# Issuing the loads of x from ScalarE's queue instead of SyncE's in a two-network graph kernel

## The chip, the cores and the metric

The kernel runs on one core of one Trainium2 chip. The metric is the device time of one execution in microseconds, lower is better; the time before is a median of three runs. Engines are named as the profile names them: PE (TensorE, matrix products), PEld (its weight loads), DVE (VectorE), ACT (ScalarE), POOL (GpSimd), SP (SyncE, which here only issues DMAs). A name such as SPq or ACTq stands for what the sequencer of that engine does itself: register arithmetic, waits, and issuing a DMA.

## What is computed

50,000 nodes carry 128 features each, and 12,500 edges join them. Every node goes through two residual graph networks; nodes without an incoming edge need only the dense part:

```python
h = relu(layernorm(x))
x = x + L0(h)          # messages by edge type, mean over incoming edges, 4 heads of 32 features
h = relu(layernorm(x))
x = x + L1(h)          # two relational layers, each: h @ root + bias + messages,
                       # then layernorm, scale and shift, leaky relu
```

The messages use `W = einsum(comp, weight)` over 8 bases, gathered at the source of each edge and summed at its target. The rows that this document turns on belong to the dense part, which runs over all 50,000 nodes: load x, norm, two layers with a norm each, add x, store.

## The kernel before

The dense part is cut into 100 items of 500 nodes. An item is a tile of 125 partitions with 4 nodes of 128 features each, 250 KB. Each item goes through three thirds, each a list of numbered steps. X0 to X6 take the moments of the loaded rows (DVE), their root (ACT), normalize (ACT, four instructions into `nd`), transpose (PE), relu (ACT, `fd`) and multiply by the first root matrix (PE). Y0 to Y5 are the first layer's norm: Y0 is the squares of the rows in PSUM (ACT, four `Square` instructions with a sum each, and then a root), followed by an inverse and scaling on DVE, a transpose, scale and shift on ACT, leaky relu on DVE and the second matrix. Z0 to Z6 do the same for the last norm: Z0 is its squares and root on ACT, Z1 the inverse and the scaling on DVE, Z2 the transpose, Z3 scale and shift on ACT, Z4 leaky relu on DVE, Z5 the transpose back, and Z6 adds x and writes `outr`, from which SP stores the item.

The edges take 25 groups of 500. After a start the program has four stages of 25 rounds each, and every engine goes through a round's steps by one list per stage, written out by hand (`ORDER_P`, `ORDER_A`, `ORDER_B`, `ORDER_C`). Stage P counts edges by type for the normalization (steps C) beside one dense item per round. Stage A does the first network's edge part (E, G, L) beside two items per round; the steps of the second carry a prime, so Z0 and Z0' are both in a round. Stage B does the first relational layer's messages (N, M, U) beside one item per round. Stage C does the second layer and has no dense work. In stage P a round works on item n with its Z steps, on n+1 with its Y steps and on n+2 with its X steps; the other two stages are staggered the same way.

x is loaded into `xin`, which has NX = 4 slots; item n uses slot n mod 4. `d_x[slot]` counts the arrival of a load, and the first step of the X third (the moments, line 1123) waits for it. A slot is free once Z6 has added x into `outr`; that addition counts `d_out` up. So the load of item n+4 may start when `d_out` has reached n+1.

SP issues nearly all the large DMAs in one order. In stage P a round is: seven loads of edge ids and types, each broadcast to 32 partitions (`load_count`, for the next round, lines 392 to 397), then `store_out` of the item, which waits for `d_out`, issues the load of x for item n+4 and then the store of item n. In stage A a round is: two broadcast loads (lines 415 and 416), stores of `ye` (435) and `x1e` (437), the store of `ne` for the next group (424), `store_out` of the first item (load 364, store 371), the store of `ne2` (442), the store of `fo` (445), and `store_out` of the second item. In stage B a round is: the load of `own` (452), the store of `ye` (463), the store of `fo` (466), and `store_out`. ACT and PE issue no DMA at all; POOL issues the gathers and scatters from its own queue.

Of the kernel before, what the change touches and what calls it, by code (L numbers as in the profile page):

```python
# [40 lines left out]
NI = N // GE  # L41
# [5 lines left out]
NX = 4  # L47
# [3 lines left out]
def gnn_kernel(nc, x, src, dst_ext, dst_both, et_both, et5, w0, b0, v1, comp1, root1, bias1, g1, be1,  # L51
               v2, comp2, root2, bias2, g2, be2, out):
    ctx = ExitStack()
    with ctx:
        def sb(name, shape, dt=F32):
            return ctx.enter_context(nc.sbuf_tensor(name, shape, dt))

        def sem(name):
            return ctx.enter_context(nc.semaphore(name))
# [75 lines left out]
        xin = sb("xin", [P, NX, TG, D])  # L135
# [60 lines left out]
        d_x = [sem(f"d_x{r}") for r in range(NX)]  # L196
# [5 lines left out]
        d_yn2T, d_t2, d_z2, d_back, d_out = sem("d_yn2T"), sem("d_t2"), sem("d_z2"), sem("d_back"), sem("d_out")  # L202
# [80 lines left out]
        def dense_rows(t, n):  # L283
            return t[bass.ds(n * GE, GE), :].rearrange("(p t) f -> p t f", p=P)
# [72 lines left out]
        def _(sp):  # L357
# [5 lines left out]
            def load_x(n, r):  # L363
                sp.dma_start(xin[:, r, :, :], dense_rows(x, n)).then_inc(d_x[r], 16)

            def store_out(item):
                n, _, par, _, r = item
                sp.wait_ge(d_out, n + 1)
                if type(n) is not int or n + NX < NI:
                    load_x(n + NX, r)  # L370
                sp.dma_start(dense_rows(out, n), outr[:, par, :, :]).then_inc(d_st[par], 16)

            for r in range(NX):
# [29 lines left out]
            def pass_p(i, k, q, four):  # L403
                if not is_last(i):
                    sp.wait_ge(dve_const, 1)
                    reuse(sp, cnt_hot, i)
                    load_count(i + 1, 1 - q)
                ((last, _, _),) = steps_p(i, k, q, four)
                store_out(last)
# [18 lines left out]
            def pass_a(i, k, q):  # L428
                (last, _, _), (last1, _, _) = steps_a(i, k, q)
                if type(i) is not int or i < NG - 2:  # L430
                    sp.wait_ge(dve_const, 1)
                    sp.wait_ge(cont_ready, i + 1)
                    load_edges(i + 2, q)
                sp.wait_ge(s_yn, i + 1)
                sp.dma_start(rows_of(tab2, E, i), ye[:, :, :]).then_inc(st_zs, 16)
                sp.wait_ge(t_x1[q], k + 1)
                sp.dma_start(rows_of(x1_dram, 0, i), x1e[:, :, :]).then_inc(st_x1, 16)
                if not is_last(i):
                    store_sources(*ahead(i, k, q))
                store_out(last)  # L440
                sp.wait_ge(t_norm, i + 1)
                sp.dma_start(rows_of(tab1, 0, i), ne2[:, :, :]).then_inc(st_nt, 16)
                sp.wait_ge(dve_const, 1)
                sp.wait_ge(t_h, i + 1)
                sp.dma_start(grp(own1_dram, i, GE), fo[:, :]).then_inc(st_h, 16)
                store_out(last1)
# [256 lines left out]
        def _(act):  # L703
# [3 lines left out]
            def root_of(mv, col, scale, ready, n, done):  # L707

                act.wait_ge(ready, n)
                nc.scalar.activation(mv[:, :, ROOT], mv[:, :, col], ACT.Sqrt, bias=epst[0:P, :],  # L710
                                     scale=scale).then_inc(done, 1)

            def squares(b, sq, mv, ready, n, summed, done):

                act.wait_ge(ready, n)
                for j in range(TG):
                    t = nc.scalar.activation(sq[:, j, :], b[0:P, j * D:(j + 1) * D], ACT.Square,  # L717
                                             accum_out=mv[:, j, SUM:SUM + 1])
                t.then_inc(summed, 1)
                root_of(mv, SUM, 1.0 / D, summed, n, done)  # L720

            def normalize(dst, rows, mv, ready, n, done):

                act.wait_ge(ready, 2 * n)
                for j in range(TG):
                    t = nc.scalar.activation(dst[:, j, :], rows[:, j, :], ACT.Identity,  # L726
                                             bias=mv[:, j, SHIFT:SHIFT + 1], scale=mv[:, j, INV:INV + 1])
                t.then_inc(done, 1)

            def bring(dst, src_, ready, n, done, func):  # L730

                act.wait_ge(ready, n)
                nc.scalar.activation(dst, src_, func).then_inc(done, 1)

            def affine(dst, src_, l, ready, n, done):

                act.wait_ge(ready, n)
                nc.scalar.activation(dst, src_, ACT.Identity, bias=ln[:, 2 * l + 1:2 * l + 2],  # L738
                                     scale=ln[:, 2 * l:2 * l + 1]).then_inc(done, 1)

            def dense(x_, steps):
                kind, j, sub = x_
                item = steps[sub][THIRD[kind]]
                if item is None:
                    return
                n, _, _, _, r = item
                n = n + 1
                if (kind, j) == ("X", 1):
                    root_of(mv_d, VAR, 1.0, d_var, n, d_sd)
                elif (kind, j) == ("X", 3):  # L750
                    normalize(nd, xin[:, r, :, :], mv_d, d_rs, n, d_norm)
                elif (kind, j) == ("X", 5):
                    bring(fd[:, :], D1[:, 0:GE], d_hT, n, d_h, ACT.Relu)
                elif (kind, j) == ("Y", 0):
                    squares(D1, sq_d, mv_d1, d_y, n, d_sq, d_sd1)
                elif (kind, j) == ("Y", 3):
                    affine(fd1[:, :], D2[:, 0:GE], 0, d_ynT, n, d_t)
                elif (kind, j) == ("Z", 0):
                    squares(D2, sq_d2, mv_d2, d_y2, n, d_sq2, d_sd2)
                elif (kind, j) == ("Z", 3):  # L760
                    affine(fd2[:, :], D3[:, 0:GE], 1, d_yn2T, n, d_t2)

            act.wait_ge(pool_const, 5)
            for n_, x_ in enumerate(START):
                if n_ == BARE:
                    act.wait_ge(ld_w, 16 * 19)
                dense(x_, [(None, first_items(x_), first_items(x_))] * 2)

            def pass_p(i, k, q, four):
                for x_ in ORDER_P:  # L770
                    if x_[0] in "XYZ":
                        dense(x_, steps_p(i, k, q, four))
# [16 lines left out]
            def pass_a(i, k, q):  # L789
                n = i + 1  # L790
                for x_ in ORDER_A:
                    kind, j, _ = x_
                    if kind in "XYZ":
                        dense(x_, steps_a(i, k, q))
                    elif kind == "E":
                        edges(j, ahead(i, k, q))
                    elif (kind, j) == ("G", 0):
                        squares(E1, sq_e, mv_y, s_y, n, s_sq, s_sd1)
                    elif (kind, j) == ("G", 3):
                        root_of(mv_t, VAR, 1.0, t_var, n, t_sd)  # L800
                    elif (kind, j) == ("G", 5):
                        reuse(act, st_nt, 16 * i)
                        normalize(ne2, x1e, mv_t, t_rs, n, t_norm)
                    elif (kind, j) == ("G", 7):
                        reuse(act, st_h, 16 * i)
                        bring(fo[:, :], E3[:, 0:GE], t_hT, n, t_h, ACT.Relu)
                    elif (kind, j) == ("L", 7):
                        bring(grp(coeft, i, GE).rearrange("p (t e) -> p t e", e=P),
                              hot_bank[0:48, :].bitcast(BF16).rearrange("p (t e) -> p t e", e=128)[:, 0:TG, 0:P],
                              coef_turned, n, coef_ready, ACT.Copy)  # L810
# [631 lines left out]
```

## Time and profile before

| what | before |
|---|---|
| median of three runs | 1761.52 us (1754.12 to 1762.76) |
| profiled execution | 1756.17 us |
| its span, first to last instruction | 1754.3 us |
| mean granted TensorE clock | 0.882 |
| PE busy | 1363.2 us (78%) |
| DVE busy | 1254.6 us (72%) |
| ACT busy | 946.1 us (54%) |
| POOL busy | 930.1 us (53%) |
| loads of x, all issued by SP | 100, of which 96 behind the first four |

Stage P lies at about 42 to 305 us of the span, A at 305 to 880, B at 880 to 1330, C from 1330 to the end. The busy shares are averages over these four; a stage has to be read by itself. A time in a row of the timeline is the start, in us from the span's start, and then the duration; what stands in square brackets is how long the engine sat idle before that instruction, and which instruction of which engine ended it. A row of a window gives the stretch and its length, then busy us and number of instructions of PE, PEld, DVE, ACT and POOL, then the granted clock, the DMA engines' mean busy share and GB/s. For SP, the duration of a DMA row is how long SP was occupied with issuing it, not how long the data took.

### The profile page before, as it was taken

What the parts mean: (1) busy time and instruction counts of PE and PEld (TensorE: products, weight loads), DVE (VectorE), ACT (ScalarE), POOL (GpSimd) and SP (SyncE); (2) the same over time, 40 slices, a digit from 0 to 9 for tenths busy, and PEclk for the clock granted to TensorE, in tenths of its full rate; (3) what the DMA queues carried; (4) which work ended last, traced back from release to release, by engine and by line L of the source; (5) the groups of instructions that cost most, each with busy time, mean ns of one, the idle gap of its engine ahead of it and who ended that gap; (6) DMA issues with size and microseconds to landing.
All of it is one profiled execution on the core that took longest, in us unless ns stands there. A gap on an engine that the chain in (4) does not pass through costs nothing.

```text
span 1754.3 us, 27335 instructions
## 1 busy us (share of the span) xinstructions
PE 1363.2 (78%) x6282; PEld 853.2 (49%) x6282; DVE 1254.6 (72%) x3418; ACT 946.1 (54%) x3701; POOL 930.1 (53%) x892
## 2 busy tenths in 40 slices
PE   1666677377777777777769999999995988888985
PEld 1656566366666666666634554555542333333332
DVE  5777777677888888777747878878773565656664
ACT  1666666388888888888835555555551111221111
POOL 7554544666667766766332323223203466566664
PEclk9888888588888888888879999999996899999998
DMA  4345443355555555555322323233222122222221
GB/s 107 74 92 97 88 92 79 76 149 150 152 151 153 150 152 151 150 151 150 118 75 82 99 84 99 86 91 98 85 75 71 52 60 63 63 68 67 52 68 40
DMA packets 182962, 173.73 MB, mean 99 GB/s; under 512 B 45477, under 2 KB 150416, under 8 KB 182914
## 3 DMA queue, kind: packets, MB, share of 16 engines
q1 hardware_dynamic: 136514, 140.98, 28.1%
q0 software_dynamic: 46400, 32.22, 8.7%
q8 instruction: 17, 0.28, 0.1%
q14 instruction: 31, 0.25, 0.1%
HBM read 96.00 MB, written 77.05 MB: 99 GB/s over the span
## 4 chain that ended last, share of the span: by engine, by line
PE 44%; DVE 17%; issue 12%; ACT 11%; DMA 8%; POOL 4%; SPq 3%; DVEq 1%; POOLq 0%; ACTq 0%
PE bank L1015 18%; PE bank L874 7%; PE bank L890 6%; PE bank L1018 5%; DMA et5b<-in_et 5%; PE bank L879 4%; ACT sq_d L717 3%; DMA gat<-tab,nowidx 3%; POOL out L683 2%; ACT ne L726 2%; ACT nd L726 2%; POOL gat L652 2%; DVE st_d L1123 2%; ACT fd L738 2%; PE bank L884 1%
## 5 line engine op out<-in xcount | busy, mean ns | idle before, releaser
L1015 PE MATMUL bank<-scaled,wt 128*128 128x500 f32 x800 | 427.1, 627 | 17.0 <-DVE scaled L1349 17.0
L874 PE MATMUL bank<-ident,nd 125*128 125x125 f32 x1200 | 235.4, 332 | 198.3 <-DVE nd L1144 177.4
L534 POOL DMA_INDIRECT gat<-in_x,nowidx x200 | 255.3, 1276 | 137.4 <-DVE x1e L1311 84.8
L1349 DVE TENSOR_TENSOR scaled<-fe,bank 128x500 f32<-128x500 f32 x400 | 259.6, 670 | 75.1 <-PE bank L1018 60.3
L652 POOL DMA_INDIRECT gat<-tab,nowidx x200 | 243.8, 1219 | 91.9 <-issue 47.0
L874 PEld LDWEIGHTS bank<-ident,nd 125*128 125x128 f32 x1200 | 162.8, 169 | 249.3 <-DVE nd L1144 135.4
L717 ACT ACTIVATE sq_d<-bank 125x128 bf16<-125x128 f32 x800 | 208.5, 274 | 136.4 <-PE bank L890 136.4
L726 ACT ACTIVATE nd<-xin,mv_d 125x128 f32<-125x128 f32 x400 | 163.9, 482 | 107.0 <-DVE mv_d L1139 107.0
L738 ACT ACTIVATE fd<-bank,ln 128x500 f32<-128x500 f32 x200 | 151.8, 759 | 74.6 <-PE bank L874 72.8
L1149 DVE SCALAR_TENSOR_TENSOR zd<-fd 128x500 f32<-128x500 f32 x200 | 135.0, 675 | 73.4 <-ACT fd L738 72.8
L683 POOL DMA_INDIRECT out<-x1b,nowout x100 | 121.7, 1217 | 116.0 <-issue 109.7
L1015 PEld LDWEIGHTS bank<-scaled,wt 128*128 128x128 f32 x800 | 126.4, 193 | 96.2 <-issue 74.3
L717 ACT ACTIVATE sq_e<-bank 125x128 bf16<-125x128 f32 x300 | 78.5, 277 | 164.0 <-PE bank L879 159.7
L540 POOL COPY nowidx<-sidx 125x4 int32 (+1 forms) x50 | 9.6, 192 | 295.1 <-PE bank L874 214.7
L578 POOL DMA_INDIRECT node_row<-nowrow x100 | 138.0, 1380 | 49.9 <-issue 33.6
L717 ACT ACTIVATION_READ_ACCUMULATOR sq_d<-bank 125x1 f32 x800 | 164.2, 205 | 0.0
L738 ACT ACTIVATE te<-bank,ln 128x500 f32<-128x500 f32 x75 | 57.4, 765 | 193.9 <-PE bank L874 193.9
L1018 PEld LDWEIGHTS bank<-coeft,sel 48*128 48x128 bf16 x400 | 33.6, 94 | 251.0 <-issue 248.2
L1018 PE MATMUL bank<-coeft,sel 48*128 (+1 forms) x400 | 147.8, 391 | 0.0
L1144 DVE TENSOR_TENSOR nd<-bank,mv_d 125x512 f32<-125x512 f32 x200 | 138.4, 692 | 6.9
L595 POOL DMA_INDIRECT rowsrc<-node_row,nowsrc x100 | 122.3, 1223 | 30.3 <-issue 24.2
L890 PEld LDWEIGHTS bank<-wt,zd 128*125 128x125 f32 x800 | 134.6, 237 | 5.6
(153 smaller groups left out, 2439.1 us busy)
## 6 DMA issues: line engine op xcount, KB each, us to landing
xin<-in_x SPq DMA_DIRECT2D x100, 250.0 KB
out<-outr SPq DMA_DIRECT2D x100, 250.0 KB
tab<-ne SPq DMA_DIRECT2D x50, 250.0 KB
tab<-ye SPq DMA_DIRECT2D x50, 250.0 KB
own_dram<-fo SPq DMA_DIRECT2D x50, 250.0 KB, 2.4
own<-own_dram SPq DMA_DIRECT2D x50, 250.0 KB, 5.5
dstb<-in_dst_ext SPq DMA_DIRECT2D x25, 250.5 KB, 4.4
et5b<-in_et SPq DMA_DIRECT2D x25, 250.0 KB, 8.9
```

What stands on the lines that cost most here:

```text
L534: pool.indirect_dma_start(out=gat[:, q, j, :], out_offset=None, in_=x, in_offset=bass.IndirectOffsetOnAxis(ap=nowidx[:, q, j:j + 1], axis= ...
L652: pool.indirect_dma_start(out=gat[:, q, j, :], out_offset=None, in_=tab, in_offset=bass.IndirectOffsetOnAxis(ap=nowidx[:, q, j:j + 1], axi ...
L683: pool.indirect_dma_start(out=out, out_offset=bass.IndirectOffsetOnAxis(ap=nowout[:, j:j + 1], axis=0), in_=x1b[:, q, j, :], in_offset=Non ...
L717: t = nc.scalar.activation(sq[:, j, :], b[0:P, j * D:(j + 1) * D], ACT.Square, accum_out=mv[:, j, SUM:SUM + 1])
L726: t = nc.scalar.activation(dst[:, j, :], rows[:, j, :], ACT.Identity, bias=mv[:, j, SHIFT:SHIFT + 1], scale=mv[:, j, INV:INV + 1])
L738: nc.scalar.activation(dst, src_, ACT.Identity, bias=ln[:, 2 * l + 1:2 * l + 2], scale=ln[:, 2 * l:2 * l + 1]).then_inc(done, 1)
L874: t = nc.tensor.transpose(b[:, j * P:(j + 1) * P], rows[:, j, :], ident[0:P, 0:P])
L890: t = nc.tensor.matmul(o, cols[:, e], wt[:, l, 0, :], start=False, stop=last and more is None)
L1015: nc.tensor.matmul(E1[:, 0:GE], wt[:, l, 1 + b, :], scaled[:, b % NS, :], start=(b == 0), stop=(b == B1 - 1)).then_inc(m_mm, 1)
L1018: nc.tensor.matmul(coef_bank[(b + NQ) % NQ][:, 0:GE], sel[:, l * B1 + b + NQ, :], grp(coeft, i, GE), start=True, stop=True).then_inc(m_bc, 1)
L1144: v.tensor_tensor(dst[:, :, :], rows4(b), mv[:, :, INV:INV + 1].to_broadcast([P, TG, D]), ALU.mult).then_inc(done, 1)
L1349: v.tensor_tensor(scaled[:, b % NS, :], fe[:, q, :], coef_bank[b % NQ][:, 0:GE], ALU.mult).then_inc(m_sc, 1)
```

## The change

`store_out` on SP no longer loads x. Instead ACT issues the load, at Z0, directly behind the four squares and the root of that step. For item n it waits until `d_out` has reached n, which says that item n-1 is done with its slot, and loads item n+3 into that slot. In number and size the loads are the same: items 4 to 99, that is 24 in stage P (items 1 to 24 in their Z third), 50 in stage A and 22 in stage B. The first four loads stay on SP. Nothing is changed in what DVE, PE and POOL do.

```diff
             def store_out(item):
                 n, _, par, _, r = item
                 sp.wait_ge(d_out, n + 1)
-                if type(n) is not int or n + NX < NI:
-                    load_x(n + NX, r)
                 sp.dma_start(dense_rows(out, n), outr[:, par, :, :]).then_inc(d_st[par], 16)
...
                 elif (kind, j) == ("Z", 0):
                     squares(D2, sq_d2, mv_d2, d_y2, n, d_sq2, d_sd2)
+                    n = item[0]
+                    if type(n) is not int or 0 < n <= NI - NX:
+                        ahead_ = n + (NX - 1)
+                        act.wait_ge(d_out, n)
+                        act.dma_start(xin[:, (r + NX - 1) % NX, :, :], dense_rows(x, ahead_)
+                                      ).then_inc(d_x[(r + NX - 1) % NX], 16)
```

Three places of the instruction streams follow. The rows give line, operation, destination and sources; ISA and REGISTER_ALU are register work of the sequencer. Lines are those of each kernel's own file, so ACT's 717 before is 715 after, and SP's 371 is 369.

ACT in a round of stage A, from the root of the edge rows' norm (`mv_t`, step G3) to the relu of the next edge group (`fe`, step E5). The two rows with `sq_d` are the squares of Z0' and then of Y0', each with its root behind it. Before:

```order
L710 ACTIVATE mv_t<-mv_t,epst 125x4
L717 ACTIVATE sq_d,mv_d<-bank 125x128 x4
L710 ACTIVATE mv_d<-mv_d,epst 125x4
L717 ACTIVATE sq_d,mv_d<-bank 125x128 x4
L710 ACTIVATE mv_d<-mv_d,epst 125x4
L733 ACTIVATE fe<-bank 128x500
```

The same place after:

```order
L708 ACTIVATE mv_t<-mv_t,epst 125x4
L715 ACTIVATE sq_d,mv_d<-bank 125x128 x4
L708 ACTIVATE mv_d<-mv_d,epst 125x4
L762 ISA
L762 DMA xin<-in_x 125x512
L715 ACTIVATE sq_d,mv_d<-bank 125x128 x4
L708 ACTIVATE mv_d<-mv_d,epst 125x4
L731 ACTIVATE fe<-bank 128x500
```

The load and its register work now stand between the root of Z0' and the squares of Y0'.

SP in a round of stage A, from the store of `x1e` to the store of `fo`. Before:

```order
L437 DMA x_dram<-x1e 125x4x128
L424 DMA tab<-ne 125x4x128
L364 DMA xin<-in_x 125x512
L371 DMA out<-outr 125x512
L442 DMA tab<-ne 125x4x128
L445 DMA own_dram<-fo 128x500
```

After:

```order
L435 DMA x_dram<-x1e 125x4x128
L422 DMA tab<-ne 125x4x128
L369 DMA out<-outr 125x512
L440 DMA tab<-ne 125x4x128
L443 DMA own_dram<-fo 128x500
```

The store of `out` now follows the store of `ne` directly.

SP in a round of stage P, from `store_out` to the end of `load_count`. Before:

```order
L364 ISA
L364 DMA xin<-in_x 125x512
L371 ISA
L371 DMA out<-outr 125x512
L392 ISA
L392 DMA dstb<-in_dst_both 32x501
L392 ISA
L392 DMA dstb<-in_dst_both 32x501 x2
L395 DMA et5b<-in_et_both 32x500
L395 ISA
L395 DMA et5b<-in_et_both 32x500 x2
L397 DMA et5b<-in_et 32x500
```

After:

```order
L369 ISA
L369 DMA out<-outr 125x512
L390 ISA
L390 DMA dstb<-in_dst_both 32x501
L390 ISA
L390 DMA dstb<-in_dst_both 32x501 x2
L393 DMA et5b<-in_et_both 32x500
L393 ISA
L393 DMA et5b<-in_et_both 32x500 x2
L395 DMA et5b<-in_et 32x500
```

One DMA of 250 KB and its register work have gone from ahead of the seven count loads.

## Rows read from the trace of the kernel before

**Rows 1.** Windows over stages A and B.

```profile
305.00:880.00 575.00, 404.03 (x2350) 335.66 (x2350) 448.94 (x1593) 466.90 (x1822) 381.13 (x364) 0.79 0.49 142
880.00:1330.00 450.00, 426.68 (x1809) 220.90 (x1807) 337.66 (x777) 230.53 (x933) 126.87 (x127) 0.97 0.30 87
```

**Rows 2.** The tile xin: issue durations (ns min/median/max), and what ended its users' idle time (us, times).

```profile
L364 SPq DMA_DIRECT2D xin<-in_x x100: 264/293/3277, 1.9 to 1269.2; - x100
...
  DVE mv_d L1139: 107.0, 25
  DVE relno L1110: 0.3, 1
```

**Rows 3.** DVE's waits in stage P: us in total, times, longest.

```profile
DVE scaled L1215 <- DMA et5b<-in_et: 20.3, 13, 3.4
```

**Rows 4.** Timeline of SP in one round of stage P.

```profile
116.57 0.27 SPq L364 DMA_DIRECT2D xin<-in_x  x1
117.02 0.29 SPq L371 DMA_DIRECT2D out<-outr  x1
117.54 2.79 SPq L392 DMA_DIRECT2D dstb<-in_dst_both  x3
...
121.86 0.37 SPq L397 DMA_DIRECT2D et5b<-in_et  x1
```

**Rows 5.** Windows over two rounds of stage P, with a wait for counts and without.

```profile
125.70:137.90 12.20, 7.48 (x41) 6.89 (x41) 8.02 (x25) 6.66 (x26) 6.51 (x5) 0.74 0.40 82
137.90:147.30 9.40, 6.51 (x48) 5.40 (x47) 7.85 (x24) 6.58 (x27) 4.88 (x4) 0.98 0.51 103
```

**Rows 6.** Timeline of ACT in stage P: the roots of Z0 and of X1.

```profile
127.56 0.30 ACT L710 ACTIVATE mv_d<-mv_d,epst 125x4 f32<-125x4 f32 x1
130.19 0.30 ACT L710 ACTIVATE mv_d<-mv_d,epst 125x4 f32<-125x4 f32 x1 [2.33 <-DVE mv_d L1128]
```

**Rows 7.** Timeline of SP in two rounds of stage A.

```profile
571.55 2.16 SPq L364 DMA_DIRECT2D xin<-in_x  x1
...
590.89 2.63 SPq L424 DMA_DIRECT2D tab<-ne  x1
593.83 1.92 SPq L364 DMA_DIRECT2D xin<-in_x  x1
595.95 0.66 SPq L371 DMA_DIRECT2D out<-outr  x1
...
602.25 0.29 SPq L364 DMA_DIRECT2D xin<-in_x  x1
```

**Rows 8.** Timeline of ACT in the same rounds of stage A.

```profile
572.11 0.28 ACT L717 ACTIVATE sq_d<-bank 125x128 bf16<-125x128 f32 x1 [0.49 <-PE bank L890]
...
583.82 0.49 ACT L710 ACTIVATE mv_d<-mv_d,epst 125x4 f32<-125x4 f32 x2
...
593.64 0.30 ACT L710 ACTIVATE mv_d<-mv_d,epst 125x4 f32<-125x4 f32 x1
593.84 0.26 ACT L717 ACTIVATE sq_d<-bank 125x128 bf16<-125x128 f32 x1
```

**Rows 9.** Timeline of DVE in stage A: the inverse for Y1 and the last leaky relu.

```profile
584.79 0.17 DVE L1133 RECIPROCAL mv_d<-mv_d 125x4 f32<-125x4 f32 x1
...
600.50 0.68 DVE L1149 SCALAR_TENSOR_TENSOR zd<-fd 128x500 f32<-128x500 f32 x1 [0.34 <-ACT fd L738]
```

**Rows 10.** Timeline of SP: the first load of x in stage A's first and last rounds.

```profile
348.00 3.00 SPq L364 DMA_DIRECT2D xin<-in_x  x1
...
877.93 1.57 SPq L364 DMA_DIRECT2D xin<-in_x  x1
```

**Rows 11.** Timeline of all engines at the start of a round of stage B.

```profile
1050.57 0.69 DVE L1176 TENSOR_TENSOR outr<-xin,bank 125x512 f32<-125x512 f32 x1
...
1051.67 0.30 ACT L710 ACTIVATE mv_d<-mv_d,epst 125x4 f32<-125x4 f32 x1
...
1053.88 0.67 DVE L1349 TENSOR_TENSOR scaled<-fe,bank 128x500 f32<-128x500 f32 x1
```

## The prediction

> **What bounds the kernel now.** I read the stages one by one, first by windows, then by each engine's waits, then in the timeline of two neighbouring rounds.
>
> Stage B is PE's: 426.68 of 450 us busy, at a granted clock of 0.97 [rows 1]. What ACT loses there matters only if PE comes to wait for it. Stage C has no dense work and no load of x.
>
> In stage A no engine is full: ACT is busy for 466.90 of 575 us, DVE for 448.94, PE for 404.03 [rows 1]. A round of some 22 us is a ring: DVE sets the pace in the first half, PE turns and multiplies in between, and ACT runs without a gap from the squares of Z0' and Y0' through the normalizations to the last scale and shift. The ring shows where DVE stands still for 0.34 us until ACT has written `fd` [rows 9]. Work added to ACT ahead of that point lengthens the round.
>
> In stage P the bound is the count loads. DVE waits for `et5b` in 13 of the 25 rounds, 20.3 us in all [rows 3]. A round with such a wait takes 12.20 us, one without 9.40; the difference is more than the wait, since PE's granted clock was 0.74 of its 2.4 GHz level in the first and 0.98 in the second [rows 5]. These loads come from SP, which sends the load of x and the store ahead of them [rows 4].
>
> What does not bind is x itself. Instructions that use `xin` were held up by nothing but two results of DVE; no idle time there ended with a load [rows 2]. Loading x at another moment can thus gain nothing by x arriving sooner. What can move the time is what SP no longer does, and what ACT does in its place.
>
> **SP's side, stage P.** From the issue of the load of x to that of the store is 117.02 - 116.57 = 0.45 us, of which 0.27 is the issue itself and the rest register work [rows 4]. Where DVE waits for the counts, they can come that much sooner: 13 x 0.45 = 6 us less. The outer bound is that each waiting round becomes one that doesn't wait: 13 x (12.20 - 9.40) = 36 us less. The other bound is zero, since the same 250 KB still have to be moved during the same burst, only by another queue. I take 6 us: only the issue time is certain to leave the path. ACT's own issue is covered in the waiting rounds: behind the root of Z0 at 127.56 it has nothing to do until DVE's moments come at 130.19, an idle time of 2.33 us [rows 6].
>
> **SP's side, stages A and B.** Nothing waits there for SP's stores in a way that 0.45 us would change; SP itself waits for DVE's and ACT's results before nearly each of them. I put this at zero.
>
> **ACT's side, stage B, 22 loads.** SP issues them without a backlog. The root of Z0 is over at 1051.97, and the first thing that anyone wants from the instructions behind it is `fe`, read by DVE at 1053.88 [rows 11]. An issue of 0.45 us fits in between. Zero. The new wait for `d_out` is met as well: the addition that counts it ends at 1051.26, 0.71 us before the root does [rows 11].
>
> **ACT's side, stage A, 50 loads.** Half stand behind Z0. There SP has no backlog (its load of x takes 0.29 us at 602.25 [rows 7]), and the next thing wanted, the roots of Y0 and X1, is done by 584.31 while DVE takes up Y0's at 584.79, a slack of 0.48 us [rows 8, 9]. Zero.
>
> The other 25 stand behind Z0', ahead of the squares of Y0', in the half where ACT has no gap. Here the price is open, because no row of before shows ACT issuing a DMA. Two rows bound it.
>
> Low end: the 0.45 us of SP's row, of which 0.20 hide behind the root (593.64 to 593.84 [rows 8]). That is 0.25 us each, 6 us in 25 rounds, and less where ACT stood idle for 0.49 us anyway, as at 572.11 [rows 8], which is every other round: 3 to 6 us.
>
> High end: the same load, issued by SP at the same moment of the round. It comes right behind the store of `ne`, which alone holds SP for 2.63 us, and it takes 1.92 us at 593.83 and 2.16 at 571.55, against 0.27 to 0.29 where nothing is ahead of it [rows 7, 4]. The first round of the stage has 3.00, the last 1.57, and all 25 are long [rows 10]. SP was standing there until earlier transfers had been taken up. If ACT meets the same queue in front of it, its squares of Y0' wait until SP's load was through: 595.75 - 593.84 = 1.91 us in the one kind of round, 573.71 - 572.11 = 1.60 in the other [rows 7, 8]. The mean of 1.75 x 25 rounds is 44 us. If SP's store is let in first, the load follows it and about 0.6 us come on top (the store's 0.66 [rows 7]), 60 us in all.
>
> I take the 44: the nearest row is the same transfer at the same place, and its length there comes from the transfers ahead of it, which the change leaves where they are.
>
> The Trainium skill (Perfetto Trace Analysis, section DMA Instruction — HWDGE) says that the sequencers that issue such DMAs share one block that makes the descriptors, and that it is locked for one of them at a time. By that rule ACT would stand behind SP's store and the sum would be the high end, by the low row alone 3 to 6; no row of this trace can tell, because only SP issues such DMAs in it.
>
> **The sum** is made against the profiled execution, 1756.17 us, which lies 5 us below the median of 1761.52 and inside the runs' spread: 1756 - 6 (stage P) + 44 (stage A) + 0 (stage B) = 1794 us. With 1.2 us a round in place of 1.75 it would be 1780; with 60 us in stage A and nothing won in P, 1816.
>
> **Rival 1, ACT's queue is its own all through.** Then ACT pays 0.25 us a round, and stage P wins its 6: 1756 - 6 + 3 to 6 = 1753 to 1756, and up to 1762 as the median goes. For it: the backlog that SP met may belong to SP's own queue, and a load in another queue would pass by. Against it: all that stood ahead of SP's load is still under way when ACT issues, and it uses the same 16 DMA engines, against which the page counts every queue. Such a time is no change: a measurement of this kernel can tell about 0.5%, 9 us.
>
> **Rival 2, faster: the count loads lose what stood ahead of them.** Place: the seven count loads of stage P. In the round shown, three of them take SP 2.79 us to issue behind the load and the store of x [rows 4]. If ACT's load doesn't hold them up, the wait shrinks by more than 0.45 us. It decides from 1.56 us on (20.3 / 13), where the wait is gone and the clock no longer falls. Half of the 36 us bound gives 18; with 5 us on ACT that is 1756 - 18 + 5 = 1743, at best 1756 - 36 + 3 = 1723. For it: a wait that costs more than its length [rows 5]. Against it: ACT issues some 2 us later than SP did, in the middle of the count loads (root at 127.56 [rows 6]), and needs rival 1's free queue as well.
>
> The Trainium skill (Perfetto Trace Analysis, section DMA Optimizations) advises to spread DMAs over the engines that can issue them where descriptor generation is the bottleneck. By that rule stage P would go this way; that the issue is what holds SP is seen in the 2.79 us [rows 4], that ACT's queue is free of it no row here shows.
>
> **Rival 3, the change doesn't do what it says:** the wait for `d_out` comes last on ACT. With a margin of 0.71 us in the closest place read [rows 11] this needs DVE to slip by as much against ACT; 0.3 us in 50 loads of stage A would make 15 us, 1756 - 6 + 6 + 15 = 1771.
>
> **How the numbers follow.** The forecast has 0.50, rival 1 0.27, rival 2 0.20, rival 3 0.03. Slower by over 0.5% is the forecast and half of rival 3, 0.52 with rounding; within 0.5% is rival 1, 0.27; faster is rival 2 and the edge of rival 1, 0.21. The forecast's own range is 1778 to 1812. The range for all has to reach over rival 1 into rival 2, which together hold nearly half: 1744 to 1810. It leaves out the lower part of rival 2 and the end with 60 us.
>
> **What the next profile would show.** ACT's row for the load in stage A's second half: about 2 us behind Z0', 0.3 behind Z0, and stage A longer by some 44 us with DVE idle for ACT's root of Y0'. Stage P shorter by about 6 us, with the wait for `et5b` down to some 14 us. Stage B the same length. The prediction is wrong if that row stays at 0.3 us throughout (rival 1), if stage P falls by more than 15 us (rival 2), or if ACT's idle time before the load is ended by `outr` (rival 3).

## The result, and the profile after

The changed kernel takes 1735.28 us (median of 4 runs, 1733.81 to 1737.53) where the kernel before took 1762.14 beside it. The ratio is 0.9854, with a 95% interval from 0.9824 to 0.9883: faster by 1.5%. The forecast was 1794. The profiled execution of after took 1737.53 us; its span of 1735.7 stands against 1754.3 of before, so 18.6 us are to be found in the two traces.

The page of after has the same busy engines, and a queue that was not there before, q10, with the 96 loads of x that ACT now issues (of q1's 140.98 MB before, 116.40 are left):

```profile
PE 1363.9 (79%) x6282; PEld 850.4 (49%) x6282; DVE 1254.0 (72%) x3418; ACT 947.9 (55%) x3701; POOL 925.4 (53%) x892
...
q1 hardware_dynamic: 124034, 116.40, 23.6%
...
q10 hardware_dynamic: 12480, 24.58, 3.9%
```

The stages are cut at the same instructions in both traces: from the first to the last `outr` of stage P, from there to the first `mean`, from the first to the last `mean` (stage A). The windows of before (the columns after the length are busy time and count of PE, PEld, DVE, ACT and POOL, then granted clock, DMA share, GB/s):

```profile
51.70:304.20 252.50, 170.81 (x1008) 149.35 (x1008) 189.87 (x553) 159.28 (x624) 131.18 (x110) 0.82 0.45 90
304.20:335.40 31.20, 10.73 (x42) 7.90 (x41) 18.42 (x30) 7.23 (x34) 23.10 (x18) 0.61 0.37 81
335.40:868.00 532.60, 385.80 (x2267) 321.53 (x2267) 423.14 (x1536) 451.66 (x1749) 358.18 (x347) 0.80 0.50 146
```

and of after:

```profile
52.10:285.40 233.30, 169.90 (x1009) 146.03 (x1009) 188.61 (x553) 158.96 (x623) 126.28 (x110) 0.84 0.45 98
285.40:311.90 26.50, 10.43 (x42) 7.71 (x41) 18.74 (x31) 7.34 (x34) 17.76 (x13) 0.69 0.31 88
311.90:844.40 532.50, 381.60 (x2265) 319.17 (x2266) 423.65 (x1536) 454.08 (x1749) 363.63 (x351) 0.81 0.49 146
```

Stage P is 19.2 us shorter, the passage to stage A 4.7, stage A the same to 0.1 us. From the last `mean` to the end it is 886.3 us before (1754.3 - 868.0) and 891.3 after (1735.7 - 844.4), and the start is 0.4 us later: -19.2 - 4.7 - 0.1 + 5.0 + 0.4 = -18.6. The 5.0 us behind stage A are not told from scatter. Stage C, which no kernel of this study touches, is 1.5 of them (373.2 us before and 374.7 after, from the first to the last `x1b` of DVE, and 372.9 to 380.3 over all their traces). The other 3.4 lie between the last `mean` and the first `x1b`: 500.2 us before and 503.6 after, where the kernels with ACT's loads in stage B read 500.1 to 505.2 and those without 497.9 to 500.3.

**Stage P.** DVE's waits for DMAs of SP from 42 to 296 us in after (us in total, times, longest), the answer to [rows 3]:

```profile
DVE mask L1251 <- DMA et5b<-in_et: 5.3, 1, 5.3
DVE scaled L1219 <- DMA et5b<-in_et: 3.9, 7, 1.0
```

The second row was 20.3 us in 13 rounds before. The first is the wait for stage A's first edge loads at the passage, which in before was

```profile
DVE mask L1247 <- DMA et5b<-in_et: 10.3, 1, 10.3
```

One round of SP's timeline in stage P of after, beside [rows 4]:

```profile
139.74 0.29 SPq L369 DMA_DIRECT2D out<-outr  x1
140.28 1.28 SPq L390 DMA_DIRECT2D dstb<-in_dst_both  x3
141.65 1.33 SPq L393 DMA_DIRECT2D et5b<-in_et_both  x3
143.08 0.37 SPq L395 DMA_DIRECT2D et5b<-in_et  x1
```

The three loads of `dstb` took 2.79 us to issue in the round shown of before, 1.28 here. From the head of the burst to the last count load it was 121.86 - 116.57 = 5.29 us, and is 143.08 - 139.74 = 3.34. The round shown of before is one of its longer ones: over the 24 rounds the mean of this stretch is 4.48 us before and 3.44 after, 1.04 less. ACT's load of x falls among the count loads: in the round shown it was issued at 142.03.

**Stage A.** The tile `xin` in after (ns min/median/max; below it what ended the idle time of its users), beside [rows 2]:

```profile
L762 ACTq DMA_DIRECT2D xin<-in_x x96: 264/270/572, 54.6 to 1248.4; - x96
...
  DMA out<-outr: 8.5, 5
  DMA xin<-in_x: 1.1, 1
```

No load of x took ACT over 0.57 us. The timeline of SP in stage A of after, beside [rows 7], and then that of ACT, beside [rows 8]:

```profile
568.77 5.84 SPq L422 DMA_DIRECT2D tab<-ne  x1
574.92 2.98 SPq L369 DMA_DIRECT2D out<-outr  x1
...
586.63 6.37 SPq L435 DMA_DIRECT2D x_dram<-x1e  x1
593.33 5.05 SPq L422 DMA_DIRECT2D tab<-ne  x1
```

```profile
569.81 0.27 ACTq L762 DMA_DIRECT2D xin<-in_x  x1
570.39 0.28 ACT L715 ACTIVATE sq_d<-bank 125x128 bf16<-125x128 f32 x1 [0.43 <-PE bank L894]
...
592.07 0.27 ACTq L762 DMA_DIRECT2D xin<-in_x  x1
592.38 0.28 ACT L715 ACTIVATE sq_d<-bank 125x128 bf16<-125x128 f32 x1 [0.16 <-issue]
```

At 569.81 SP had been held in its store of `ne` for 1.04 us and stayed there for 4.8 more; at 592.07 it was 5.4 us into its store of `x1e`. ACT handed over its load in 0.27 us both times. It was so throughout: 40 of the 50 loads in stage A were issued while SP was held in an issue of 0.7 to 7.7 us, and none of the 50 took over 0.28 us. What that costs ACT is in its waits in stage A, those of after first and then those of before:

```profile
ACT fd L736 <- PE bank L878: 31.0, 30, 2.4
ACT sq_d L715 <- PE bank L894: 30.0, 35, 1.4
ACT sq_d L715 <- issue: 8.4, 32, 0.3
```

```profile
ACT fd L738 <- PE bank L874: 40.7, 36, 2.4
ACT sq_d L717 <- PE bank L890: 32.3, 36, 1.1
```

8.4 us in 32 places are idle time that the issue makes, and the idle time that PE made fell by 12.0 us (from 73.0 to 61.0). In this execution the one took the place of the other.

### The profile page after: what moved, and what is told of

It is laid out like the page before. It is cut to its first block, busy times and chain, and to the rows that moved or that the text cites. A ratio compares the mean times of both kernels' runs of the same rounds, so it can differ in the third digit from the quotient of the medians.

```text
span 1735.7 us, 27295 instructions
## 1 busy us (share of the span) xinstructions
PE 1363.9 (79%) x6282; PEld 850.4 (49%) x6282; DVE 1254.0 (72%) x3418; ACT 947.9 (55%) x3701; POOL 925.4 (53%) x892
## 3 DMA queue, kind: packets, MB, share of 16 engines
q1 hardware_dynamic: 124034, 116.40, 23.6%
q10 hardware_dynamic: 12480, 24.58, 3.9%
## 4 chain that ended last, share of the span: by engine, by line
PE 43%; DVE 17%; issue 12%; ACT 10%; DMA 7%; SPq 4%; POOL 4%; DVEq 1%; POOLq 0%; ACTq 0%
PE bank L1019 18%; PE bank L878 7%; PE bank L894 5%; PE bank L1022 5%; PE bank L883 4%; DMA et5b<-in_et 3%; DMA gat<-tab,nowidx 3%; ACT sq_d L715 3%; ACT nd L724 2%; POOL out L681 2%; DVE st_d L1127 2%; POOL gat L650 2%; ACT ne L724 2%; ACT fd L736 2%; PE bank L888 1%
## 5 line engine op out<-in xcount | busy, mean ns | idle before, releaser
L1019 PE MATMUL bank<-scaled,wt 128*128 128x500 f32 x800 | 431.7, 633 | 17.2 <-DVE scaled L1353 17.2
L878 PE MATMUL bank<-ident,nd 125*128 125x125 f32 x1200 | 229.6, 328 | 181.7 <-DVE nd L1148 161.8
L576 POOL DMA_INDIRECT node_row<-nowrow x100 | 133.5, 1335 | 50.0 <-issue 33.7
L1022 PEld LDWEIGHTS bank<-coeft,sel 48*128 48x128 bf16 x400 | 33.6, 94 | 252.5 <-issue 249.6
```

What stands on the lines that cost most here:

```text
L878: t = nc.tensor.transpose(b[:, j * P:(j + 1) * P], rows[:, j, :], ident[0:P, 0:P])
L1019: nc.tensor.matmul(E1[:, 0:GE], wt[:, l, 1 + b, :], scaled[:, b % NS, :], start=(b == 0), stop=(b == B1 - 1)).then_inc(m_mm, 1)
L1022: nc.tensor.matmul(coef_bank[(b + NQ) % NQ][:, 0:GE], sel[:, l * B1 + b + NQ, :], grp(coeft, i, GE), start=True, stop=True).then_inc(m_bc, 1)
```

## The experiments

Stage lengths of all traces, cut as above (us). "P+" is stage P with the passage to stage A, and the wait is DVE's for `et5b` in stage P. Each row is one trace. How far one trace can be trusted shows in after, e5_act_twice, e9_small_first and e10_late_second, which have the same stage P: 231.9 to 236.8 us for P, 258.4 to 264.2 for P+.

| kernel | ratio to before (interval) | P | P+ | A | wait, rounds |
|---|---|---|---|---|---|
| before | 1 | 252.5 | 283.7 | 532.6 | 20.3, 13 |
| after | 0.9854 (0.9824 to 0.9883) | 233.3 | 259.8 | 532.5 | 3.9, 7 |
| e1_p_only | 0.9902 (0.987 to 0.9934) | 232.0 | 262.1 | 533.9 | 2.7, 7 |
| e2_ab_only | 0.9977 (0.9944 to 1.0009) | 253.7 | 281.1 | 537.4 | 20.8, 12 |
| e3_sp_behind | 0.9869 (0.9832 to 0.9906) | 229.3 | 258.1 | 533.0 | none |
| e4_tiny | 0.9925 (0.9896 to 0.9954) | 242.4 | 269.9 | 537.0 | 9.1, 12 |
| e6_full | 1.0238 (1.0214 to 1.0262) | 286.3 | 317.2 | 533.6 | 51.7, 14 |
| e5_act_twice | 1.0069 (1.0042 to 1.0095) | 232.7 | 259.2 | 567.9 | 4.0, 7 |
| e9_small_first | 1.0101 (1.0059 to 1.0143) | 231.9 | 258.4 | 567.5 | 2.3, 4 |
| e10_late_second | 0.9878 (0.9841 to 0.9915) | 236.8 | 264.2 | 536.7 | 4.6, 6 |
| e11_twice_in_p_b | 0.9853 (0.983 to 0.9876) | 238.9 | 265.0 | 536.7 | 4.9, 7 |
| e7_behind_edges | 0.9841 (0.9813 to 0.987) | 228.7 | 249.2 | 533.4 | none |
| e8_after_edges | 0.9846 (0.9825 to 0.9867) | 235.9 | 257.1 | 537.4 | 5.3, 7 |

**Which half of the change does it.** First ACT's loads in stage P alone, then in stages A and B alone. The difference to after, on the side of SP and of ACT (the other kernel has the two conditions the other way round):

```diff
 sp.wait_ge(d_out, n + 1)
+if sp_loads(n):            # stages A and B
+    load_x(n + NX, r)
...
-if type(n) is not int or 0 < n <= NI - NX:
+if act_loads[0] and (type(n) is not int or 0 < n <= NI - NX):
```

> ACT issues the loads of x in stage P alone (items 4 to 27); in stages A and B SP issues them as before the change. If all of the gain is stage P's and the switch behind it, the time is that of the changed kernel within 0.3%: about 0.985 of the kernel before, 1736 us. If moving the loads in stages A and B also gains, it is slower than the changed kernel by that much; if it costs (25 issues behind Z0' at 0.25 us and the waits of outr for the store), it is 6 to 10 us faster, about 0.981.

> The reverse: ACT issues the loads in stages A and B alone, SP in stage P as before. If ACT's issue in stage A is covered, the ratio to the kernel before is 1.000 within 0.3%. If the 25 issues behind Z0' lengthen the rounds by 0.25 us each, 1.003 to 1.004. The prediction's 44 us, which would be 1.025, should not come, since the changed kernel's trace shows 0.27 us for each issue.

Measured: 1741.62 us and 1759.42, with before at 1762.02 beside them. Stage P alone brings a shorter stage P and most of the gain; stages A and B alone move nothing that can be measured. The first is 6 us above the 1736 that was expected if all of the gain is stage P's; its interval overlaps that of after, and the trace has no 6 us for stages A and B, so this stays open. DVE's wait in stage P of the second kernel is that of before:

```profile
DVE scaled L1229 <- DMA et5b<-in_et: 20.8, 12, 4.0
```

Its loads on ACT were as quick as in after:

```profile
L771 ACTq DMA_DIRECT2D xin<-in_x x72: 264/270/572, 328.0 to 1271.1; - x72
```

**What in stage P makes the gain.** Three kernels. The first takes ACT out altogether: SP issues the load of x as in before, but in stage P behind the count loads of the next round rather than ahead of them (the difference to before):

```diff
-if type(n) is not int or n + NX < NI:
+if sp_loads(n):            # in stage P: the last round only
     load_x(n + NX, r)
...
 ((last, _, _),) = steps_p(i, k, q, four)
+n, _, _, _, r = last
+if type(n) is not int or n > 0:
+    load_x(n + NX - 1, (r + NX - 1) % NX)
 store_out(last)
```

> ACT issues no DMA. In stage P, SP issues the load of x behind the seven count loads of the next round in place of ahead of the store; stages A and B are as before. Theory of the issue time: the counts come 0.45 us sooner and the ratio is about 0.997 (6 us). Theory of the data ahead: the 250 KB no longer stand in front of the counts in SP's queue, and most of the gain comes without ACT, 0.986 to 0.990; unless x itself, some 5 us later, comes late for the moments, which would show as idle time of DVE ended by the load.

Measured: 1734.87 us, level with after, and stage P of 229.3 us, 4.0 less than after's. A round of SP in this kernel:

```profile
137.56 0.29 SPq L378 DMA_DIRECT2D out<-outr  x1
138.08 1.28 SPq L399 DMA_DIRECT2D dstb<-in_dst_both  x3
139.46 1.33 SPq L402 DMA_DIRECT2D et5b<-in_et_both  x3
140.88 0.38 SPq L404 DMA_DIRECT2D et5b<-in_et  x1
141.47 0.27 SPq L364 DMA_DIRECT2D xin<-in_x  x1
```

The burst of count loads stands as in after, and the load of x follows it in the same queue. DVE waits for no count load any more in stage P. So the gain belongs to the place in SP's order, not to the second queue.

The next two kernels put something back into the old place of after, ahead of the store, while ACT goes on loading x: a DMA of 1 KB, which costs the issue and hardly any bytes, and a copy of 250 KB to a spare place in memory, which costs both. (Neither transfer is used.) The 1 KB are 125 rows of 8 bytes and make as many packets as the load of x: q1 has 127,284 packets with them against 124,034 in after, 130 for each of the 25, and 96 loads of x are 12,480 on q10, 130 each. So this kernel puts back the issue and the packets, and leaves out the bytes.

```diff
 sp.wait_ge(d_out, n + 1)
+sp.dma_start(dummy[:, bass.ds(n * 2, 2)], x[bass.ds(n * GE, P), 0:2])    # e4_tiny
...
+sp.dma_start(dummy[bass.ds(n * P, P), 0:TG * D], dense_rows(x, n))       # e6_full
 sp.dma_start(dense_rows(out, n), outr[:, par, :, :])
```

> The changed kernel, and in stage P SP issues a load of 1 KB (125 rows of 8 bytes, into a tile that nobody reads) where the load of x stood, so that SP's issue time is back but not the data. Theory of the issue time: the gain of stage P is lost, ratio 0.997 to 1.000. Theory of the data ahead: only 0.45 us in the rounds that wait come back, at most 6 us, ratio 0.985 to 0.989.

> The changed kernel, and in stage P SP issues a copy of 250 KB of x into a DRAM buffer that nobody reads, where the load of x stood: issue time and data ahead of the counts, both, while ACT loads x as in the changed kernel. Theory of the data ahead: stage P (first to last outr) is back at 250 us or above, against 242 with the 1 KB load in that place and 233 without any. Theory of the issue time: 242, as with 1 KB.

Measured: 1745.92 us and 1799.06. The waits of DVE in stage P, with 1 KB and with 250 KB:

```profile
DVE scaled L1227 <- DMA et5b<-in_et: 9.1, 12, 1.6
```

```profile
DVE scaled L1228 <- DMA et5b<-in_et: 51.7, 14, 5.4
```

With the issue and its packets put back, stage P with its passage grows from 259.8 to 269.9 us, 10.1 of the 23.9 that the change saved there. By subtraction the rest, 269.9 to 283.7, goes with the bytes of the 250 KB that stood ahead of the counts. The medians say the same, 0.9854, 0.9925 and 1: the time fell between the two that were expected, and about half of the gain is either part; which is the larger, single traces with some 6 us of scatter don't tell. The 250 KB copy is no exact measure of the second part: it also writes to memory, its issue takes SP 0.78 us in the median where the 1 KB took 0.28, and it costs 57 us in P+ against after, more than the load of x did in before (24). It shows the direction.

**What an issue costs ACT in stage A.** After's loads were quick. This kernel adds a second one of 1 KB on ACT right behind each load of x in stage A (nothing uses it):

```diff
 act.dma_start(xin[:, (r + NX - 1) % NX, :, :], dense_rows(x, ahead_))
+if twice[0]:               # stage A
+    act.dma_start(spare[:, bass.ds(n * 2, 2)], x[bass.ds(n * GE, P), 0:2])
```

> The changed kernel, and in stage A ACT issues a second DMA of 1 KB (125 rows of 8 bytes, into a tile that nobody reads) behind each of the 50 loads. In the changed kernel ACT stands idle for some 0.17 to 0.31 us at a load without stage A (532.5 us from the first to the last mean) getting longer than before. If the ring of stage A has room for that at every place, the second issue of 0.45 us is covered too and stage A stays at 532 to 537 us. If the room is used up, 25 x 0.45 = 11 us at Z0' and up to 25 x 0.25 = 6 us at Z0 come on top: 544 to 550 us, ratio to the kernel before 0.992 to 0.995.

Measured: 1772.83 us, before 1757.41; at most 550 us had been expected for stage A. The added DMAs (ns min/median/max), one place in ACT's timeline, ACT's wait for the issue in stage A, and the window of stage A:

```profile
L768 ACTq DMA_DIRECT2D scrap<-in_x x50: 284/414/2823, 306.5 to 893.3; - x50
```

```profile
572.87 0.27 ACTq L765 DMA_DIRECT2D xin<-in_x  x1
573.34 0.88 ACTq L768 DMA_DIRECT2D scrap<-in_x  x1
574.34 0.28 ACT L718 ACTIVATE sq_d<-bank 125x128 bf16<-125x128 f32 x1 [1.47 <-issue]
```

```profile
ACT sq_d L718 <- issue: 49.5, 38, 3.3
```

```profile
311.20:879.10 567.90, 379.42 (x2265) 316.18 (x2265) 427.75 (x1536) 453.64 (x1749) 369.94 (x352) 0.82 0.48 137
```

The first DMA of each pair still takes 0.27 us; the second is held for up to 2.82. ACT's idle time for the issue rises by 41.1 us (8.4 to 49.5) and stage A by 35.4. So stalls of ACT behind Z0 and Z0' do lengthen the stage by most of their length, as the forecast had it for Z0'; the single load of the change doesn't stall. Whether SP is held at the moment doesn't settle how long the second one takes. 34 of the 50 were issued while SP was held for over 0.6 us, and took 0.58 us in the median against 0.31 for the other 16; but 8 of the 34 took under 0.32, and the one shown took 0.88 while SP was issuing nothing (from 573.10 to 578.59).

From this I took it that a DMA is held up by large transfers of its own queue ahead of it. The same kernel with the two in the other order, the small one first:

> The kernel after, with the 1 KB load that the kernel before this one (two DMAs of ACT in stage A) had behind each load of x now ahead of it. Theory (a DMA is held up only by large transfers of its own queue that are ahead of it): the small one finds nothing ahead and takes 0.28 us, the load of x behind it again 0.27 us (under 0.4 in the median, under 0.7 at most); ACT loses only the second issue with its register work, some 0.3 to 0.5 us in 50 places, 15 to 25 us more idle time for the issue than the kernel after, and stage A is 10 to 20 us longer than 532.5, not 35: about 1748 to 1760 us. Rival (whatever comes second on ACT is held up, because all sequencers share one place that SP's stores keep full): the load of x takes the 0.4 us in the median and 2.8 at most that the small one took as the second, and stage A is again about 568 us: 1773 us.

Measured: 1775.65 us, before 1759.45. The rows of the small DMA and of the load of x over stage A:

```profile
L766 ACTq DMA_DIRECT2D scrap<-in_x x50: 283/285/308, 305.4 to 891.5; - x50
```

```profile
L768 ACTq DMA_DIRECT2D xin<-in_x x47: 269/542/2376, 324.4 to 869.6; - x47
```

That theory falls: with only 1 KB ahead of it, the load of x now takes 0.54 us in the median and up to 2.38, and stage A is again 567.5 us. What comes second is held, whether it has 1 KB or 250. (Both make 130 packets; a second DMA of few packets was not tried.) The next theory: ACT can hand over one DMA at once, and a further one has to wait until that one has been taken up. Two kernels try it. The first issues the extra DMA behind the next four squares and their root:

```diff
 squares(D1, sq_d, mv_d1, d_y, n, d_sq, d_sd1)
+if late:                   # filled behind each load of x in stage A
+    n = late.pop()
+    act.dma_start(spare[:, bass.ds(n * 2, 2)], x[bass.ds(n * GE, P), 0:2])
```

> The kernel after, with the extra 1 KB load of ACT in stage A not right behind the load of x, but behind the four squares and the root that follow, some 1.3 us later. Theory (an engine can hand over one DMA at once, however full SP's queue is; the next has to wait until that one has been taken up): by then the load of x has been taken up nearly everywhere, the extra one takes 0.28 us in the median and under 1.5 us at most, ACT loses the issue with its register work, 0.3 to 0.5 us in 50 places, and stage A is 10 to 20 us longer than 532.5. Rival (ACT's own queue stays full for as long as SP's does once there is anything in it): 0.4 us in the median and over 2 us at most, as in the two kernels before, and stage A again about 568 us.

Measured: 1745.52 us, before 1766.51. The added DMAs, and one place in ACT's timeline (the load of x had been issued at 576.13):

```profile
L759 ACTq DMA_DIRECT2D scrap<-in_x x50: 283/285/742, 312.5 to 867.5; - x50
```

```profile
577.62 0.30 ACT L711 ACTIVATE mv_d<-mv_d,epst 125x4 f32<-125x4 f32 x1
577.80 0.28 ACTq L759 DMA_DIRECT2D scrap<-in_x  x1
```

1.7 us behind the first, the second is free: 0.28 us, at most 0.74. Stage A takes 536.7 us, 31 less than with the two close together. (I had expected 10 to 20 us over 532.5 for the issue alone; it was 4.2, no more than kernels with one load show.)

The second kernel leaves stage A as in after and puts the extra DMA right behind the load of x in stages P and B:

> The kernel after, with the extra 1 KB load of ACT right behind the load of x in stages P (24) and B (22), and not in stage A. Theory (the second waits for the first to be taken up, and that takes long only where SP's transfers are being taken up at the same time): in stage B, where SP issues little, 0.28 to 0.45 us each; in stage P, where ACT's load falls into SP's seven count loads, part of them over 0.5 us, up to 1.5; stage B the same length, stage P 0 to 8 us longer: 1735 to 1746 us. Rival (any second DMA within half a microsecond is held up, whatever SP does): 0.4 us in the median and over 1 us at most in stage B too.

Measured: 1741.58 us, before 1766.51. The added DMAs in stage P and in stage B:

```profile
L768 ACTq DMA_DIRECT2D scrap<-in_x x24: 278/285/482, 54.6 to 284.6; - x24
```

```profile
L768 ACTq DMA_DIRECT2D scrap<-in_x x21: 284/286/429, 919.9 to 1255.3; - x21
```

In stage B the second is as quick as the first, as expected, and also in stage P, where I had expected some over 0.5 us since SP's count loads are being issued then. The hold shows in stage A alone. Two things are seen there that the other stages lack: SP is held for long in its own issues, and more is moved, 146 GB/s against 98 in stage P (after) and 87 in stage B [rows 1]. No run here separates the two.

**A version that needs no DMA on ACT.** In the passage to stage A DVE still waited for the first edge loads, 5.3 us in after and 8.0 in e3. These loads need only `cnt_hot`, so they can stand ahead of the last store of stage P. Once on top of e3 and once on top of after:

```diff
 ((last, _, _),) = steps_p(i, k, q, four)
...
+if is_last(i):
+    sp.wait_ge(cnt_hot, NG)
+    load_edges(0, 0)
+    load_edges(1, 1)
 store_out(last)
```

> No DMA on ACT. As in the run where SP issues the load of x behind the count loads, and besides SP issues the two edge loads with which stage A begins ahead of the store of the last item of stage P, as soon as the last counts have been read. DVE waited 8.0 us for these loads in that run (10.3 before the change). If nothing else is late there, some 6 to 8 us less than that run: 1727 to 1729 us, ratio 0.980 to 0.983.

> The changed kernel with the same earlier issue of stage A's first edge loads; DVE waited 5.3 us for them. Some 4 to 5 us less than the changed kernel: 1730 us, ratio 0.982 to 0.984. If ACT's loads slow down SP's stores in stage A (outr waited 8.5 us for them), it stays 2 to 5 us behind the version without a DMA on ACT.

Measured: 1730.01 and 1731.54 us, before 1757.41 (one chip). The passage takes 20.5 us instead of 28.9 in e3, and 21.2 instead of 26.5 in after. The whole times agree in direction, but their intervals overlap those of e3 and after. The lowest ratio of the study, 0.9841, by a hair that its interval doesn't resolve, belongs to a kernel that issues nothing from ACT.

## Why the prediction was wrong

**What bounds the kernel, and that x itself doesn't**, held. The seven count loads of stage P were where the time could move, and it moved there. The loads of x, issued about 2 us later in stage P, made DVE wait 1.1 us in all, once in stage A.

**ACT's issue in stage A, +44 us, is the step that failed.** It took SP's 1.92 and 2.16 us [rows 7] for the length that this transfer has at this moment of the round. The trace of after says 0.27 us, with SP held at the same moment, and stage A kept its length (532.6 and 532.5 us). SP's load had stood behind a store of SP's own; ACT's load was the first that ACT had handed over for over 10 us. The rows at hand allowed this reading as well: where nothing of SP's own was ahead, its load took 0.27 to 0.29 us [rows 4, 7]. The nearest row was the one that was like it in what its own engine had issued just before, not the one that was like it in time.

The other half of the step, that a stall there goes straight into the stage, was right in the main: 41.1 us more of it made stage A 35.4 us longer (e5_act_twice). And a stall of the kind that I feared exists one DMA further on: two in a row on ACT in stage A cost those 35 us.

The Trainium skill (Perfetto Trace Analysis, section DMA Instruction — HWDGE) says that the issuing sequencers share one block for making descriptors and take it by a lock, and that the time for the lock is part of the length shown for the instruction. If what held SP were its use of that block, ACT's rows should have had a wait in them; 40 rows issued while SP was held, of at most 0.28 us, show none. What the second of two shows in stage A, and only there, would agree with such a block, but no run here tells it from other causes.

**The low end of the same step, 3 to 6 us,** is about what the traces leave room for. The six kernels with one load on ACT in each half of stage A read 532.5, 533.6, 536.7, 537.0, 537.4 and 537.4 us there, the four without (before, e1, e3, e7) 532.6, 533.0, 533.4 and 533.9. The means are 535.8 and 533.2. That is 2.6 us, of which scatter may be the whole or hide some more.

**SP's side in stage P, -6 us, was mis-sized.** It measured -19.2, and -4.7 at the passage, which the sum didn't have (there DVE's wait for the first edge loads fell from 10.3 to 5.3 us). The 6 counted 0.45 us of issue and register work in the 13 rounds that waited; the last count load was in fact issued 1.04 us sooner in the mean (4.48 to 3.44 us behind the head of the burst). Putting a DMA of 0.28 us back in every round (e4_tiny, mean 3.95) cost 10.1 us with the passage: 5.2 are DVE's waits in stage P (7 rounds to 12), 1.4 its wait in the passage, and the rest is not broken down. The other 13.8 us, by subtraction, are what I held to be zero: the 250 KB ahead of the counts. The argument for zero was that the same bytes move in the same burst through another queue; but they no longer move ahead of all seven counts. In after they are issued among them, and e3_sp_behind has them behind in the same queue and wins as much.

**Stage B and the wait for `d_out`** were put at zero, and no run tells otherwise: ACT was kept waiting by `outr` once in stage A, for 0.6 us, and the 3.4 us around stage B are not told from scatter (above).

**The rivals.** It went by rival 2, with rival 1's free queue as its condition. Its 18 us in stage P were close to the 19.2, in part by luck: half of the bound was chosen, not worked out. The objection that weighed against it, that ACT's load comes in the middle of the count loads, describes what happened, but cost little: DVE still waited 3.9 us in 7 rounds, and none with the load behind the counts. Of the signs named for the next profile, stage P falling by more than 15 us and the row of 0.3 us throughout both came.

The Trainium skill (DMA: Bandwidth & Descriptors, section Issuing engines are not separate DMA queues) says that DMAs from several engines run on the same DMA engines, and that issuing from more than one saves only the issuing time. The runs agree that the second queue was not the source of the gain: without it, e3_sp_behind and e7_behind_edges are as fast. They show beside it that the issuing time is not all: putting the issue back cost 10.1 us of 23.9, and the order, with the bytes ahead of the counts, goes with the rest.

**Left open.** Why SP's stores in stage A got slower is not settled (below), nor what it is in stage A that holds the second DMA of ACT: SP's long issues and the higher rate of transfer both go with it.

## What to carry to other kernels

Before pricing a DMA on a new engine, look at what that engine itself has just issued: a row of a backed-up queue prices the queue, not the moment. Where a wait ends with small loads, look first at what is queued ahead of them, and try the other order in the same queue before a second engine. And count a removed wait at its length or a little more: 16.4 us of DVE's waits left stage P (20.3 to 3.9), and 19.2 us of its time, with the granted clock there up from 0.82 to 0.84.

## What the runs showed of the hardware

ACT hands over a 250 KB load in 0.27 us (0.264 to 0.572 in 96 places), 40 of them with SP held for 0.7 to 7.7 us beside it; with the register work around it, up to 0.3 us of idle time is left on ACT. A second DMA half a microsecond later took 0.41 or 0.54 us in the median and 2.8 or 2.4 at most in stage A (1 KB or 250 KB, both 130 packets), and 0.48 at most in stages P and B. 1.7 us later it took 0.28 in the median, 0.74 at most.

With the loads of x gone from its queue, SP was held longer in stage A, not shorter: its stores of the dense items took 0.70 to 0.87 us in the median in the four kernels whose stage A has SP's loads, and 1.59 to 2.04 in the nine with ACT's (from 320 to 850 us). Two of them, e3_sp_behind (all loads on SP) and after, ns min/median/max:

```profile
L378 SPq DMA_DIRECT2D out<-outr x48: 273/850/1887, 323.9 to 842.1; - x48
```

```profile
L369 SPq DMA_DIRECT2D out<-outr x48: 281/2012/4176, 324.1 to 844.6; - x48
```

DVE came to wait for such a store in after, 8.5 us in 5 places, and 15.1 us in 7 in e2_ab_only, with stage A at 532.5 and 537.4 us. These waits don't set the stage's length: e8_after_edges has none of them, and its stage A takes 537.4 too.
